# Layer 0 of a two-layer attention kernel: the order of the mask grid, the variance root, the operand loads and the banks of a batch

**Profiler page.** One profiled execution on the slowest core, in us unless ns is written; L12 is line 12 of the kernel. 1 busy time (PEld: TensorE's weight loads), 2 busy tenths in 40 slices (PEclk: granted clock), 3 DMA queues, 4 the chain that ended last, 5 costly groups with the idle time before them and its releaser, 6 DMA issues. The chain is left out here.

```text
span 4146.3 us, 49550 instructions
## 1 busy us (share of the span) xinstructions
PE 3754.6 (91%) x14816; PEld 2162.4 (52%) x14816; DVE 2350.6 (57%) x2876; ACT 1965.8 (47%) x2783; POOL 1782.4 (43%) x935
## 2 busy tenths in 40 slices
PE   4889899899899899899899974899999999999997
PEld 3545455455455455455456431445555555555554
DVE  4454554554563553553554531567686777768676
ACT  1234344344344344344344443357575665657564
POOL 0455475476575466565466684013031312213030
PEclk7999999999999999999999997899999999999999
DMA  6344424434434434433433312325463635455452
GB/s 213 94 125 138 128 81 147 128 94 134 131 105 119 135 106 116 134 113 111 132 123 113 91 56 73 82 77 159 125 205 88 203 99 177 117 154 170 118 159 82
DMA packets 241685, 513.62 MB, mean 124 GB/s; under 512 B 45008, under 2 KB 50768, under 8 KB 239344
## 3 DMA queue, kind: packets, MB, share of 16 engines
q1 hardware_dynamic: 239344, 509.51, 40.9%
q10 hardware_dynamic: 2048, 0.53, 0.1%
HBM read 326.65 MB, written 115.34 MB: 107 GB/s over the span
## 5 line engine op out<-in xcount | busy, mean ns | idle before, releaser
L1262 POOL TENSOR_TENSOR zacc<-zacc,prob 128x1024 f32<-128x1024 f32 x448 | 1084.6, 2426 | 637.3 <-ACT prob L808 637.2
L1090 DVE TENSOR_REDUCE nmax<-ps_s 128x1 f32<-128x1024 f32 x512 | 626.5, 1224 | 811.4 <-PE ps_s L632 809.2
L808 ACT ACTIVATE prob<-ps_t 128x1024 f32<-128x1024 f32 x512 | 524.3, 1024 | 1178.2 <-PE ps_t L614 619.3
L1804 ACT ACTIVATE prob<-ps_s,nmax 128x1024 f32<-128x1024 f32 x512 | 569.1, 1112 | 505.7 <-DVE nmax L1933 501.4
L1933 DVE TENSOR_REDUCE nmax<-ps_s 128x1 f32<-128x1024 f32 x512 | 602.3, 1218 | 229.9 <-PE ps_s L1635 215.0
L648 PE MATMUL ps_o<-prob,vt 128*64 128x512 f32 x2048 | 510.4, 620 | 1.1 <-ACT prob L808 1.1
L1647 PE MATMUL ps_o<-prob,vs 128*64 128x512 f32 x2048 | 499.9, 609 | 5.1 <-DVE vs L1944 4.4
L613 PE MATMUL ps_t<-qa,ka 128*128 128x512 f32 x1024 | 456.3, 446 | 36.7 <-ACT prob L808 26.7
L632 PE MATMUL ps_s<-ka,qa 128*128 128x512 f32 x1024 | 361.3, 434 | 134.5 <-DVE nmax L1090 96.7
L614 PE MATMUL ps_t<-qb,kb 70*128 70x512 f32 x1024 | 412.4, 403 | 0.0
L520 PE MATMUL ps_f<-x0h,wqk 128*128 128x512 f32 x960 | 354.3, 410 | 20.7 <-DVE ssq L1120 13.1
(11 more groups left out here) (218 smaller groups left out, 5462.9 us busy)
## 6 DMA issues: line engine op xcount, KB each, us to landing
wm<-split_weights SPq DMA_DIRECT2D x114, 512.0 KB, 4.2
split_queries_keys<-sh SPq DMA_DIRECT2D x128, 256.0 KB, 2.0
split_queries_keys<-sl SPq DMA_DIRECT2D x128, 256.0 KB, 2.2
wqk<-split_qk_weights SPq DMA_DIRECT2D x60, 512.0 KB, 4.3
xraw<-in_x SPq DMA_DIRECT2D x8, 2048.0 KB, 7.7
qa<-split_queries_keys SPq DMA_DIRECT2D x64, 256.0 KB
ka<-split_queries_keys SPq DMA_DIRECT2D x64, 256.0 KB
qb<-split_queries_keys SPq DMA_DIRECT2D x64, 256.0 KB
```

The source lines that it names most:

```text
L808: act.activation(prob[SLOT[i]][:], ps_t[:], ACT.Exp).then_inc(exp_ok, 1)
L1090: dve.tensor_reduce(nmax[:, at:at + 1], ps_s[:], AX_X, ALU.max, negate=True).then_inc(max_ok, 1)
L1262: pool.tensor_tensor(zacc[j][:], zacc[j][:], prob[SLOT[2 * s + j]][:], ALU.add).then_inc(zacc_ok, 1)
L1804: act.activation(prob[SLOT[i + j]][:], ps_s[j][:], ACT.Exp, bias=nmax[:, n:n + 1], accum_out=zsum[:, n:n + 1]).then_inc(exp_ok, 1)
```

**Starting point.**

| | us |
|---|---|
| time, median of 3 | 4149.65 (4144.41 to 4151.71) |
| profiled execution | 4148.3 |
| its span | 4146.3 |
| TensorE busy | 3754.6 (91%) |
| VectorE busy | 2350.6 (57%) |
| ScalarE busy | 1965.8 (47%) |
| GpSimd busy | 1782.4 (43%) |
| mean granted TensorE clock | 0.953 |

**Computes.**

```python
def _L0_conv_ref(x, ...):                     # x: 8 batches, 512 channels, 32 x 32
    m = sigmoid(einsum('bchw,nc->bnhw', x, Wsp) + bsp)
    mg = (adaptive_avg_pool2d(m, 7, 7) > 0.5)
    mask = mg[..., ih[:, None], iw[None, :]]              # back to 32 x 32, per head
    cw = sigmoid(relu(x.mean((2, 3)) @ Wse1.T + bse1) @ Wse2.T + bse2)
    xf = (x * cw).reshape(B, C, N).transpose(0, 2, 1)     # N = 1024
    Q, K, V = heads(xf @ Wq.T + bq), heads(xf @ Wk.T + bk), heads(xf @ Wv.T + bv)
    bias = (1 - mf[..., :, None] * mf[..., None, :]) * -1e9
    attn = softmax(Q @ K.T / 8 + bias) @ V @ Wo.T + bo
    y = xf + attn
    return (y - mean(y)) * rsqrt(var(y) + 1e-5) * gamma + beta
```

**Change tried.** The grid's transfers (`spread_gate`) are issued in step 7, as soon as the gate is there, and no longer behind the load of x; VectorE reads them one step later. The variance is copied by ScalarE from PSUM to `sq[0]`, and that copy frees the bank; the root works on the copy, and VectorE's part of it goes to GpSimd. The steps of mean and variance and what hangs on them are shifted. At the first step of a pair, the loads of the next pair's operands are issued ahead of the stores of queries and keys. `sp` no longer counts in the alternation of the banks, so a full batch has an even number of units, and it stands behind the first half of its step's unit. The last batch's residual has a buffer of its own (`y_last`; `home` chooses it wherever `yt` was used) and is loaded and scaled earlier. In the second step of a search the places are 1 and 2 in the place of 2 and 3.

```diff
-        MEAN_AT, VAR_AT = (13, 18), (17, 22)
+        MEAN_AT, VAR_AT = (13, 17), (18, 24)
-        SEARCH = {1: (None, 0, 1), 2: (None, 2, 3), 3: (4, 5, 6), ...
+        SEARCH = {1: (None, 0, 1), 2: (2, 3, None), 3: (4, 5, 6), ...
# the banks
-            order = [unit for s in range(S) for unit in (extra_unit(kind, s), main_unit(kind, s)) if unit]
+            order = []
+            for s in range(S):
+                both = [unit for unit in (extra_unit(kind, s), main_unit(kind, s)) if unit]
+                order += both[::-1] if ("sp", 0) in both else both
-            for count, unit in enumerate(order):
-                bank = (count + len(order)) % 2
+            count = 0
+            for unit in order:
+                bank = count % 2
                 BANK[kind, unit], BEFORE[kind, unit] = bank, had[bank]
                 had[bank] = unit
+                count += unit[0] != "sp"
+            assert count % 2 == 0
# SyncE
+                    late = kind == "first" and s <= NT
                     if t == 0 and not (kind == "first" and s == 0):
                         wait(sp, t_ps, mb * 2 * S + 2 * S + 2 * s)
                         load_second_keys(u, 1)
+                    if t == 0 and not late:
+                        first_operands(kind, mb, s)
                     if prev and prev[0] == "qk":
                         store_qk(mb, q)
...
-                    if t == 0 and ahead(kind, u):
...
-                        load_first_operands(mb + 1 + (u + 1) // PAIRS, nxt, mb * 448 + 1344 if nxt == 0 else None)
-                        load_second_queries(nxt)
+                    if t == 0 and late:
+                        first_operands(kind, mb, s)
+                    if kind != "last" and s == 7:
+                        spread_gate(mb + 2)
+                    if kind == "last" and s == 9:
+                        for g in range(NH):
+                            sp.wait_ge(res_in[g], B * 16 - 16)
+                            sp.wait_ge(qk_ps, B * 16)
+                            load_residual(B - 1, g)
-                        for g, at in enumerate((22, 27)):
+                        for g, at in enumerate((25, 31)):          # store_y
                         if s == (12 if kind == "first" else 8):
                             load_x(mb + 2)
-                        if s == 8:
-                            spread_gate(mb + 2)
-                        if s == 10:
+                        if s == 11:
                             store_mask(mb + 2)
-                        if s == 23:
+                        if s == 26:                                # load_wv
# TensorE
-                        wait(pe, rv_ok, mb * NH + n + 1)
+                        wait(pe, rc_ok, mb * NH + n + 1)
+                    three = None not in tiles
                     scores(mb, s, 0)
                     extra(kind, mb, s)
-                    search_at(0)
+                    if three:
+                        search_at(0)
                     filler(kind, mb, s, 0)
-                    if tiles[0] is None:
+                    if extra_unit(kind, s) == ("sp", 0):
+                        spatial(kind, mb)
+                    if not three:
+                        search_at(0)
# ScalarE
+                def root_of(mb, g, src):
+                    act.wait_ge(lv_ps, mb * NH + g + 1)
+                    act.activation(sq[0][:], src, ACT.Identity, bias=eps[:]).then_inc(rc_ok, 1)
-                    act.activation(scale[:], src, ACT.Ln, bias=eps[:]).then_inc(re_ok, 1)
+                    act.activation(scale[:], sq[0][:], ACT.Ln).then_inc(re_ok, 1)
-                    if prev:
+                    if prev and s:
                         evict(kind, mb, prev)
                     exps(mb, s, 0)
+                    if prev and not s:
+                        evict(kind, mb, prev)
+                    for g in range(NH):
+                        if kind != "first" and s == VAR_AT[g]:
+                            root_of(mb, g, ps_f[BANK[kind, ("lv", g)]][:])
-                        for g, first, at in ((0, 0, 14), (0, 2, 15), (1, 0, 19), (1, 2, 20)):
+                        for g, first, at in ((0, 0, 14), (0, 2, 15), (1, 0, 20), (1, 2, 21)):   # square
-                            if s == VAR_AT[g] + 4:
-                                for o in range(CC):
-                                    finish(mb, g, o)
+                            if s - VAR_AT[g] - 3 in range(CC):
+                                finish(mb, g, s - VAR_AT[g] - 3)
+                    if kind == "last" and s - 25 in range(CC):
+                        for k in range(2 * (s - 25), 2 * (s - 25) + 2):
+                            residual(B - 1, k)
# VectorE
-                    dve.scalar_tensor_tensor(ssq[:], src, eps[:], ssq[:], ALU.add, ALU.mult).then_inc(rv_ok, 1)
-                        if s == 8:
+                        if s == 9:
                             cell_rows(b)
-                        if s == 9:
+                        if s == 10:
                             cell_mask(b)
# GpSimd
+                def root_of(mb, g):
+                    pool.wait_ge(rc_ok, n + 1)
+                    pool.wait_ge(re_ok, n * 3 + 3)
+                    pool.tensor_tensor(ssq[:], ssq[:], sq[0][:], ALU.mult).then_inc(rv_ok, 1)
-                        for g, o, at in ((0, 1, 15), (0, 2, 16), (0, 3, 16), (1, 1, 20), (1, 2, 21), (1, 3, 21)):
+                        for g, o, at in ((0, 1, 15), (0, 2, 16), (0, 3, 17), (1, 1, 21), (1, 2, 22), (1, 3, 23)):
-                        for g, first, at in ((0, 0, 19), (0, 2, 20), (1, 0, 24), (1, 2, 25)):
+                            if s - VAR_AT[g] - 2 in range(CC):
+                                if s == VAR_AT[g] + 2:
                                     root(mb, g)
+                                normal(mb, g, s - VAR_AT[g] - 2)
```

More of the change, by code:

```diff
@@ L90, in layer0 @@
         xl = at("x0l", [P, CC, N], 22528, F32R)
+        y_last = at("y_last", [P, NH, CC, HALF], 22528)
         xh = sb("x0h", [P, CC, N], F32R)
@@ L164, in layer0 @@
         pre_ok, wo_ps, y_ok, tot_ok = (sem(n) for n in ("pre_ok", "wo_ps", "y_ok", "tot_ok"))
-        lm_ps, cen_ok, sq_ok, ssq_ok, lv_ps, re_ok, rv_ok, ru_ok, rn_ok, nrm_ok, fin_ok = (
-            sem(n) for n in ("lm_ps", "cen_ok", "sq_ok", "ssq_ok", "lv_ps", "re_ok", "rv_ok", "ru_ok", "rn_ok",
+        lm_ps, cen_ok, sq_ok, ssq_ok, lv_ps, rc_ok, re_ok, rv_ok, ru_ok, rn_ok, nrm_ok, fin_ok = (
+            sem(n) for n in ("lm_ps", "cen_ok", "sq_ok", "ssq_ok", "lv_ps", "rc_ok", "re_ok", "rv_ok", "ru_ok", "rn_ok",
                              "nrm_ok", "fin_ok"))
@@ L187, in layer0 @@
         SPATIAL_AT, SQUEEZE_AT, EXCITE_AT = 6, 7, 8
-        MEAN_AT, VAR_AT = (13, 18), (17, 22)
+        MEAN_AT, VAR_AT = (13, 17), (18, 24)
         X_HIGH_AT = {"first": {14: (0, 1), 15: (2, 3)}, "full": {10 + c: (c,) for c in range(CC)}, "last": {}}
         X_LOW_AT = {"first": {15: (0, 1), 16: (2, 3)}, "full": {11: (0,), 12: (1,), 14: (2,), 15: (3,)}, "last": {}}
-        SEARCH = {1: (None, 0, 1), 2: (None, 2, 3), 3: (4, 5, 6), 4: (7, 8, 9), 5: (10, 11, 12), 6: (13, 14, 15)}
+        SEARCH = {1: (None, 0, 1), 2: (2, 3, None), 3: (4, 5, 6), 4: (7, 8, 9), 5: (10, 11, 12), 6: (13, 14, 15)}
         PRE_UNITS = [("qk", n) for n in range(8)] + [("v", m) for m in range(4)]
@@ L265, in wait, with home @@
                 engine.wait_ge(signal, count)
+        def home(mb):
+            return y_last if isinstance(mb, int) and mb == B - 1 else yt
         def ahead(kind, u):
@@ L284, in load_residual @@
                     sp.wait_ge(wsp_in, 16)
-                    sp.dma_start(yt[:, g], x[one(b), :, :, g * HALF:(g + 1) * HALF]
+                    sp.dma_start(home(b)[:, g], x[one(b), :, :, g * HALF:(g + 1) * HALF]
                                  .rearrange("o p c n -> (o p) c n")).then_inc(res_in[g], 16)
@@ L290, in store_y @@
                     sp.dma_start(y[one(b), :, :, g * HALF:(g + 1) * HALF].rearrange("o p c n -> (o p) c n"),
-                                 yt[:, g]).then_inc(y_out[g], 16)
+                                 home(b)[:, g]).then_inc(y_out[g], 16)
                 def load_wqk(u, which):
@@ L345, in store_mask, with first_operands @@
                                          wide[:, r, i:i + 1, :].broadcast_to([HEADS, hi - lo, W])).then_inc(mask_out, 16)
+                def first_operands(kind, mb, s):
+                    u = s // NT
+                    nxt = (u + 1) % PAIRS
+                    if ahead(kind, u):
+                        if kind == "first" and s == 0:
+                            sp.wait_ge(ones_ok, 2)
+                        for i in range(2):
+                            sp.wait_ge(qd_out[i], mb * 64 * PAIRS + 64 * (PAIRS + u + 2) + 1)
+                        load_first_operands(mb + 1 + (u + 1) // PAIRS, nxt, mb * 448 + 1344 if nxt == 0 else None)
+                        load_second_queries(nxt)
                 def step(kind, mb, s):
```

(73 more changed lines are left out.)

**Predicted.** TensorE was taken as the first layer's limit, about 91% busy, nearly all its idle time in five waits. Gains of 177 us less 30 gave 147, so 4149.65 became about 4000 us, 8 in 10 between 3960 and 4048.

**After the run.** The kernel now needs 3.7% less time.

| | before | after |
|---|---|---|
| time, median (range), us | 4148.74 (4144.41 to 4151.71) | 3994.8 (3992.17 to 4003.57) |
| ratio | | 0.9633 (95% interval 0.9616 to 0.9651) |
| span of the profiled execution | 4146.3 | 3991.2 |
| mean granted TensorE clock | 0.953 | 0.969 |
| first load of layer 1, us from the start | 2574.2 | 2419.4 |

The kernel is 154 us faster, and all of it lies in layer 0: layer 1 starts 154.8 us earlier. A batch's length is taken from the start of VectorE's first instruction on the grid, five full batches apart (497.31 to 2030.73 before, 482.39 to 1895.70 after). A batch lost 24.0 us, so the five account for 120 us; of the rest, 15 us lie ahead of these five batches and 20 us behind them.

The account below looks back on a forecast made before the run.

Parts of the forecast that it names:

- The grid: First-layer mask grid: sent with the gate, read one step later, it ends TensorE's wait; 14 us times six batches, 84 us.
- the 3 us of clock: Behind the grid's wait in a batch, TensorE's halved clock comes back: 1.8 us lost after, an estimated 1 us before.
- The variance: ScalarE's immediate copy removes two waits for VectorE's ssq: 5.9 us a batch, 2 us with the clock, seven batches, 55 us.
- The operands ahead of the stores: Next pair's operands loaded before stores cut the wait for mask_rows, 4.3 us a batch, by perhaps 60%: 18 us.
- The even number of units: An even number of units in a batch takes away the wait for vt, 2.6 us a batch: 17 us.
- The last batch's earlier residual: In the last batch, the earlier residual gives an estimated 3 us.
- What the change adds: Mean behind GpSimd's last total (2 us a batch), mask arithmetic between searches, waits formerly hidden: 30 us off the gain.
- The way to end slower: Shifted transfers on SyncE's single queue delay next operands over 25 us a batch against 22 won: 4170 us; slower 0.04.

**Why the prediction was right.**

The prediction was 4000 us, a gain of 147 us; measured were 3994.8 us, a gain of 154 us. The main cause is the one it named: TensorE no longer stands in small waits in every batch of layer 0, for VectorE (which waited for the mask grid) and for the PSUM bank that the variance held, and with these waits a part of the time at the lower clock is gone. A full batch went from 306.7 to 282.7 us. Of these 24.0 us, 17.4 us are idle time that is gone (27.2 to 9.9 us), and 6.7 us are the same matmuls at a higher clock (granted clock 0.99 in place of 0.95).

Put back one at a time into the changed kernel, the parts cost:

| put back | time, us | full batch, us | idle, us | busy, us |
|---|---|---|---|---|
| grid sent behind x and read early | +70 | +11.2 | +10.9 | +0.3 |
| bank held until the root is done | +62 | +9.3 | +5.8 | +3.5 |
| operands behind the stores | +31 | +3.4 | +2.9 | +0.5 |

These three sum to 163 us, more than the whole 154, though two smaller parts are not among them; so their prices do not add up to the gain. The closeness of the sum is in part luck. The grid gave 14 us less than forecast, the variance 7 and the operands 13 us more, and these errors nearly cancel; 20 us of the gain and the 30 us taken off were not measured apart.

Point by point:

- The grid. Forecast: 84 us, of which 11 us of wait and 3 us of clock in each of six batches. The mechanism was right: with this part alone undone, VectorE stood 22.0 us for the grid and TensorE 14.1 us behind it. The size was 70 us, 11.2 us a batch. Two things were left out. First, the four issues of the grid's transfer take 2.8 us of SyncE's queue and, sent in step 7, push the loads of the next pair's operands back: from the last store ahead of them (start of its issue) to the first of these loads it is 9.0 us (1017.52 to 1026.53), and 6.0 us with the grid sent behind x (1047.07 to 1053.10). The search then waits 2.1 us a batch for the operands (1.0 to 3.4 us), where with the grid behind x it waited only once in five batches, 0.5 us. Second, the 3 us of clock hardly came: busy time is 272.8 us a batch with this part and 273.1 without. In three of five batches the clock falls behind the operands' wait (0.66, 0.50 and 0.70 in 5 us, behind waits of 2.2, 3.4 and 2.3 us); in the two with waits of 1.0 and 1.5 us it stays at 1.00. From these rows an estimated 1.2 us a batch are lost there, against an estimated 2.0 us behind the long wait (0.50 and 0.83 in two stretches of 5 us); the rest of the missing clock stays open. Sending the grid early in the kernel before, with nothing else changed, gained 57 us, and the operands' wait grew from 4.5 to 7.1 us in a batch.
- The variance. Forecast: 55 us, two waits of 5.9 us a batch in all and 2 us of clock. With the bank held until the root is done again, the changed kernel lost 62 us: 5.8 us of waits and 3.5 us of clock a batch. But the forecast ascribed the gain to the copy, and the copy alone, in the kernel before with the old steps, gave 17 us: both waits went, and 5.6 us of others came in their place, for the rows of maxima, an evicted `sl` and `prob`. That the shifted steps keep these away is a likely reason; the steps were not shifted by themselves.
- The operands ahead of the stores. Forecast: 18 us, 60% of a wait of 4.3 us; measured 31 us, the wait for `mask_rows` being 24 us shorter over layer 0. A likely reason for the size, not tried by itself, is that the grid's issues now stand ahead of the operands in the same queue, so that the wait to be saved was 5.5 us a batch and not 4.3.
- The even number of units. Forecast: 17 us. The wait for `vt`, 2.6 us a batch, is gone from the trace; this part was not undone by itself, so its share stays open.
- The last batch's earlier residual. Forecast: 3 us; not measured by itself.
- What the change adds. Forecast: 30 us off. The mean's wait for GpSimd's total was foreseen at about 2 us a batch and is 2.2 us. The mask's arithmetic between two searches, foreseen too, now has a wait for the row maxima of 0.6 us a batch beside it. Not foreseen was a wait of 2.9 us a batch for `sl`. In front of that `sl` stands VectorE's multiplication of `stage`, 3.26 us in each of the five full batches; the shortest of 32 is 1.22 us, the median 3.16 us. Why the wait appears only now stays open.
- The way to end slower, transfers that come late on the single queue, was real in kind (the operands' wait above) and small in size: 2.1 us a batch, 3.4 us at most, where 25 us were needed.

**What to carry to other kernels.**

A wait of a busy TensorE costs its length and, behind it, matmuls at half the clock; but how much of the second comes back differs. Here 5.8 us of waits for a bank cost 3.5 us of clock, and 10.9 us of net idle time around the grid cost 0.3 us, in part because a shorter wait stayed in the same place. In a queue that is issued in program order, moving one transfer forward moves all between back by its issue time (2.8 us of issues, 3.0 us of delay here): look at what the next engine waits for there. And a part of a schedule that gave 17 us alone cost 62 us when its main effect was taken out of the finished kernel: judge a part both ways.

**What the runs showed of the hardware.**

Once in the kernel after, a VectorE instruction took several times its usual length while GpSimd was at work. In the last batch a cast of 16 elements per partition took 7.40 us, where the median of 32 is 1.63 us and the shortest 0.175 us; in the kernel before the longest is 1.74 us. The timeline:

```profile
2271.63 7.40 DVE L1134 CAST nmx<-nmax 128x16 fp32r<-128x16 f32 x1
2271.89 2.36 POOL L1293 TENSOR_TENSOR zacc<-zacc,prob 128x1024 f32<-128x1024 f32 x1
...
2274.19 1.28 POOL L1315 TENSOR_TENSOR ssq<-ssq,sq 128x512 f32<-128x512 f32 x1
2275.41 2.36 POOL L1293 TENSOR_TENSOR zacc<-zacc,prob 128x1024 f32<-128x1024 f32 x1
2277.71 1.28 POOL L1330 TENSOR_TENSOR yt<-yt,scale 128x512 f32<-128x512 f32 x1
2279.06 0.18 DVE L1136 TENSOR_TENSOR nmx<-nmax,nmx 128x16 fp32r<-128x16 f32 x1
```

The cast ends at 2279.03, within 0.1 us of the end of four GpSimd instructions in a row (2278.99), and TensorE waited 7.3 us for what follows it, once. The Trainium skill, SBUF — State Buffer, section "SBUF: two separate sides", says that GpSimd and some of VectorE's instructions need the same pair of ports, an exclusive lock that the one that starts first holds for its whole instruction, while the other is fully blocked. The trace fits a cast that was blocked for four instructions in a row; whether this cast is one of those instructions, and whether the lock was the cause, no run here shows. It makes it plausible that moving work from VectorE to GpSimd, as this change does, is not free for VectorE; that was not tried by itself.
